# Layer-1 cross-attention: order of the rest tile, six score banks late, a shorter q preparation; denominators spread by transposition

**Profiler page.** The page is one execution under the profiler, slowest core; times in us unless marked ns, Lnnn a source line. Parts: engine busy times, 40 slices in busy tenths (PEclk is TensorE's granted clock), DMA queues, the critical chain, the costliest instruction groups (busy, mean ns, idle before and its releaser), DMA issues.

```text
span 238.4 us, 4396 instructions; the slowest of 8 cores (237.1 to 238.4 us)
## 1 busy us (share of the span) xinstructions
PE 221.5 (93%) x1724; PEld 181.3 (76%) x1724; DVE 133.6 (56%) x326; ACT 119.4 (50%) x247; POOL 38.8 (16%) x62
## 2 busy tenths in 40 slices
PE   7898899999999999889999989999999799999991
PEld 7786688889888879789995775767756599858580
DVE  0279976578587574230428649799910436053534
ACT  3364675746655663537425530166677423036563
POOL 3036840002011040560003009200000000000000
PEclk9999999999999999999999999999999999999997
DMA  5971699920000000214334329910000000000000
GB/s 87 303 184 35 189 353 331 391 108 0 3 0 0 0 3 0 66 29 69 69 64 70 68 54 312 311 48 0 3 3 3 0 4 1 0 3 0 0 0 17
DMA packets 9239, 18.96 MB, mean 80 GB/s; under 512 B 1946, under 2 KB 6402, under 8 KB 8706
## 3 DMA queue, kind: packets, MB, share of 16 engines
q1 hardware_dynamic: 9218, 18.68, 27.5%
HBM read 16.35 MB, written 0.10 MB: 69 GB/s over the span
## 4 chain that ended last, share of the span: by engine, by line
PE 69%; DVE 19%; ACT 4%; DMA 3%; issue 2%; SPq 0%; DVEq 0%; ACTq 0%
PE ps L411 12%; PE ps L502 11%; PE ps L488 7%; PE ps L479 7%; DVE negmin L1339 5%; PE ps L729 4%; PE ps L715 4%; DMA early<-in_wq 3%; DVE wide L1208 3%; PE ps L434 3%; PE ps L851 2%; PE ps L795 2%; PE ps L687 2%; PE ps L566 2%; PE ps L401 2%
## 5 line engine op out<-in xcount | busy, mean ns | idle before, releaser
L967 ACT ACTIVATE pt<-ps 128x384 fp32r<-128x384 f32 (+5 forms) x48 | 24.0, 502 | 25.8 <-PE ps L488 25.4
L502 PE MATMUL ps<-pt,split 128*128 128x384 f32 (+5 forms) x144 | 36.0, 363 | 0.2 <-DVE pt L1229 0.2
L1229 DVE TENSOR_TENSOR pt<-ps,pt 128x384 fp32r<-128x384 f32 (+5 forms) x48 | 27.3, 570 | 12.3 <-ACT pt L967 12.0
L479 PE MATMUL ps<-split,qr 128*128 128x512 f32 (+3 forms) x117 | 32.3, 400 | 1.2 <-DVE split L1182 0.6
L1056 ACT ACTIVATE wide<-ps 128x400 f32<-128x400 f32 (+1 forms) x48 | 21.0, 505 | 20.5 <-PE ps L715 20.4
L1208 DVE CUSTOM_DVE_ANT_0 wide<-ps,bias 128x512 f32<-128x512 f32 (+3 forms) x39 | 24.6, 653 | 6.4 <-PE ps L479 6.4
L502 PEld LDWEIGHTS ps<-pt,split 128*128 128x128 f32 (+1 forms) x144 | 23.9, 189 | 3.9 <-DVE pt L1229 1.5
L1339 DVE TENSOR_REDUCE negmin<-ps 128x1 f32<-128x512 f32 (+5 forms) x42 | 24.9, 647 | 1.9 <-PE ps L687 1.2
L488 PE MATMUL ps<-ident,wide 128*128 128x128 f32 (+1 forms) x156 | 25.0, 273 | 0.7 <-ACT wide L960 0.7
L479 PEld LDWEIGHTS ps<-split,qr 128*128 128x128 f32 (+1 forms) x117 | 19.6, 185 | 5.1 <-issue 1.8
L488 PEld LDWEIGHTS ps<-ident,wide 128*128 128x128 f32 (+1 forms) x156 | 19.3, 137 | 5.3 <-issue 1.4
(11 more groups left out here) (210 smaller groups left out, 334.1 us busy)
## 6 DMA issues: line engine op xcount, KB each, us to landing
early<-in_gu SPq DMA_DIRECT2D x4, 688.0 KB, 9.0
early<-in_w SPq DMA_DIRECT2D x2, 1024.0 KB, 14.4
wqkv<-in_qkv SPq DMA_DIRECT2D x2, 768.0 KB, 16.1
split<-bias SPq DMA_DIRECT2D x32, 45.1 KB
early<-in_down SPq DMA_DIRECT2D x2, 640.0 KB, 11.6
early<-in_wq SPq DMA_DIRECT2D x1, 1024.0 KB, 8.1
early<-in_wo SPq DMA_DIRECT2D x1, 1024.0 KB, 12.3
wgate<-in_wgate SPq DMA_DIRECT2D x2, 512.0 KB, 9.9
```

The source lines that it names most:

```text
L479: last = pe.matmul(dst, w[:, col:col + m], v[:, k0:k1], start=i == 0, stop=i == 2)
L502: last = pe.matmul(ps[:, 6, 0:w], lh[0:kr, c, :], rh[0:kr, tt % RING, 0:w], start=c == 0 and i == 0, stop=c == CHUNKS - 1 and i == 2)
L967: act.activation(pthi[0:kr, tt % RING, 0:w], ps[0:kr, 3 + tt % RING, 0:w], ACT.Copy).then_inc(a["pt_hi"], 1)
L1229: dve.tensor_tensor(ptlo[0:kr, tt % RING, 0:w], ps[0:kr, 3 + tt % RING, 0:w], pthi[0:kr, tt % RING, 0:w].bitcast(FP32), ALU.subtract).then ...
```

**Old kernel.**

| what | value |
|---|---|
| time, median of three runs | 241.57 us |
| the profiled execution's own time | 240.41 us |
| its span, slowest core | 238.4 us |
| granted TensorE clock, all cores | 0.992 to 0.999 |
| PE busy | 221.5 us (93%) |
| DVE busy | 133.6 us (56%) |
| ACT busy | 119.4 us (50%) |
| POOL busy | 38.8 us (16%) |
| 150.40 to 154.50 us: PE / DVE / ACT busy | 3.90 / 2.72 / 0.59 us |
| 162.00 to 172.00 us: PE / DVE / ACT busy | 10.00 / 9.32 / 6.32 us |
| 172.00 to 186.30 us: PE / DVE / ACT busy | 12.77 / 1.93 / 10.21 us |

**Computes.**

```python
def sdpa(q, k, v, causal):
    scale = 1.0 / np.sqrt(q.shape[-1])
    scores = jnp.einsum('bhqd,bhkd->bhqk', q * scale, k)
    ...
    p = jax.nn.softmax(scores.astype(jnp.float32), axis=-1).astype(q.dtype)
    return jnp.einsum('bhqk,bhkd->bhqd', p, v)
...
ci = rms_norm(hidden_states, ln_post_cross_w)
cq = heads(ci @ cq_w, NH, CHD)
ckv = encoder_outputs @ ckv_w
ck, cv = jnp.split(ckv, 2, axis=-1)
ck, cv = (heads(ck, NH, CHD), heads(cv, NH, CHD))
cctx = sdpa(cq, ck, cv, causal=False)
cctx = cctx.transpose(0, 2, 1, 3).reshape(b, l, CC)
hidden_states = hidden_states + cctx @ cdense_w
```

**Modification.** In layer 1, the rest tile (pieces 12 to 14) moves: two of its pieces are issued ahead of the transposition of round 0's maxima, the third right behind it, and VectorE takes the first maximum ahead of adding the transposed maxima. Its maxima get a slot of their own in `negmin3`. The seven filler matmuls around that transposition are dropped. From tile 27 on the score tiles use six banks in turn, the three of the pieces too, where they used three. Round 0 of the query product goes to bank 5 and is prepared from there alone; the other rounds are normalised behind it. In layers 0, 2 and 3 the diagonal is dropped: TensorE transposes the reciprocals, read with stride 0 over 128 columns.

```diff
--- before.py
+++ after.py
@@ -65,6 +65,8 @@
 AHEAD1 = CHUNKS + 3
 STEP1 = 4
 RING1 = 2 * STEP1
+WIDE1 = 27
+REST_SLOT = 2 * QUADS - 1
 MAX_ROW = 3 * CHD1
 FULL1 = QUADS * S // P
 REST1 = QUADS * S - FULL1 * P
@@ -290,8 +291,11 @@
 
         def slot1(n):
             r, u = ROWS1[n // NP]
-            return u if r is None else QUADS * (r % 2) + u
-
+            return REST_SLOT if r is None else QUADS * (r % 2) + u
+
+
+        def bank1(t):
+            return 3 + t % RING if t < WIDE1 else (3 + t - WIDE1) % (2 * RING)
 
         STEPS1 = TILES1 // STEP1
 
@@ -505,13 +509,14 @@
 
             def rb0(k):
 
-                pe.wait_ge(a["diag"], k + 1)
+                s = slot0(k, 0)
+                pe.wait_ge(a["rden"], k + 1)
                 wait(pe, a["rb_sb"], k)
                 if k == 0:
                     pe.wait_ge(cossin_ok, 1)
                 for u, rows in enumerate(UNITS0[k]):
-                    last = pe.matmul(ps[:, 7, u * P:u * P + rows], ones[0:rows, :], diag[0:rows, u, 0:rows],
-                                     start=True, stop=True)
+                    last = pe.transpose(ps[:, 7, u * P:u * P + rows],
+                                        rdn[0:rows, s + u:s + u + 1].to_broadcast([rows, P]), ident[0:rows, 0:rows])
                 last.then_inc(a["rb_mm"], 1)
 
             def c0_heads(ns):
@@ -660,8 +665,9 @@
             pe.wait_ge(gfold, C)
             pe.wait_ge(ev["d1"], 1)
             for r in range(ROUNDS):
-                last = dense(ps[:, 0, r * S:(r + 1) * S], [(wcqs[:, c, r, :], x[:, c, :]) for c in range(C)])
-                if r == 1:
+                last = dense(ps[:, 5 if r == 0 else 4, r * S:(r + 1) * S], [(wcqs[:, c, r, :], x[:, c, :]) for c in range(C)])
+                if r == 0:
+                    last.then_inc(mm["cq"], 1)
                     var(3)
             last.then_inc(mm["cq"], 1)
             b = A1
@@ -710,9 +716,14 @@
                 r, c = divmod(t, CHUNKS)
                 kr, ks = chunk_rows(c), chunk_start(c)
                 if c == 0:
-                    pe.wait_ge(b["q_z"], 2 if r == 0 else r + 3)
-                wait(pe, b["p_exp"], t - RING + 1)
-                pe.matmul(ps[0:kr, 3 + t % RING, 0:QUADS * S], kst[:, r, ks:ks + kr],
+                    pe.wait_ge(b["q_z"], 3 if r == 0 else r + 4)
+                if t < WIDE1 + RING:
+                    wait(pe, b["p_exp"], t - RING + 1)
+                elif t < WIDE1 + 2 * RING:
+                    pe.wait_ge(b["smax"], PIECES1)
+                else:
+                    pe.wait_ge(b["p_exp"], t - 2 * RING + 1)
+                pe.matmul(ps[0:kr, bank1(t), 0:QUADS * S], kst[:, r, ks:ks + kr],
                           qz[:, r, :, :].rearrange("p g q -> p (g q)"), start=True, stop=True).then_inc(b["st_mm"], 1)
 
             def pv1_tile(t):
@@ -740,11 +751,10 @@
             for n in range(CHUNKS):
                 s1_piece(n)
                 keep_warm(1, 3)
-            keep_warm(5, 3)
+            for n in range(CHUNKS, AHEAD1 - 1):
+                s1_piece(n)
             neg1(0)
-            keep_warm(2, 3)
-            for n in range(CHUNKS, AHEAD1):
-                s1_piece(n)
+            s1_piece(AHEAD1 - 1)
             for p_ in range(STEPS1 + 1):
                 if p_ < STEPS1:
                     for i in range(STEP1):
@@ -861,8 +871,8 @@
                 transposes(2)
                 pe.wait_ge(a_["pt_v"], 2)
                 pv(4, 8)
-                pe.wait_ge(a_["diag"], 1)
-                pe.matmul(ps[:, 0, 0:S], ones[0:S, :], diag1, start=True, stop=True).then_inc(a_["rb_mm"], 1)
+                pe.wait_ge(a_["rden"], 1)
+                pe.transpose(ps[:, 0, 0:S], rdn[0:S, 0:1].to_broadcast([S, P]), ident[0:S, 0:S]).then_inc(a_["rb_mm"], 1)
                 pe.wait_ge(a_["pt_a"], 1)
                 pe.wait_ge(a_["pt_v"], 3)
                 pv(8, CHUNKS).then_inc(a_["pv_mm"], 1)
@@ -1053,7 +1063,7 @@
                 kr = chunk_rows(t % CHUNKS)
                 wait(act, b["pv_mm"], t - RING1 + 1)
                 act.wait_ge(b["st_mm"], t + 1)
-                act.activation(pt32[0:kr, t % RING1, 0:QUADS * S], ps[0:kr, 3 + t % RING, 0:QUADS * S], ACT.Exp)\
+                act.activation(pt32[0:kr, t % RING1, 0:QUADS * S], ps[0:kr, bank1(t), 0:QUADS * S], ACT.Exp)\
                    .then_inc(b["p_exp"], 1)
 
             def pv1_out(r):
@@ -1215,7 +1225,7 @@
             def r0den(g):
                 s, e = slot0(g, 0), slot0(g, 0) + len(UNITS0[g])
                 dve.wait_ge(a["p_exp"], unit_index(g, len(UNITS0[g]) - 1) + 1)
-                wait(dve, a["diag"], g)
+                wait(dve, a["rb_mm"], g)
                 last_rows = UNITS0[g][-1]
                 if last_rows < P:
                     dve.reciprocal(rdn[:, s:e - 1], den[:, s:e - 1])
@@ -1320,15 +1330,16 @@
 
             b = A1
             dve.wait_ge(mm["cq"], 1)
-            chain(dve.tensor_tensor(cqs.rearrange("p (r q) -> p r q", r=ROUNDS),
-                                    ps[:, 0, 0:ROUNDS * S].rearrange("p (r q) -> p r q", r=ROUNDS),
-                                    rstd[:, :].unsqueeze(1).to_broadcast([P, ROUNDS, S]), ALU.mult))
-
-            chain(dve.tensor_scalar(qsgn[:, 0:S].bitcast(FP32R), cqs[:, 0:S], q_sign, None, ALU.mult))
+            dve.scalar_tensor_tensor(qsgn[:, 0:S].bitcast(FP32R), ps[:, 5, 0:S], q_sign, rstd[:, :], ALU.mult, ALU.mult)
+            chain(dve.tensor_tensor(cqs[:, 0:S], ps[:, 5, 0:S], rstd[:, :], ALU.mult))
             chain(dve.scalar_tensor_tensor(qfin[:, 0, :], cqs[:, 0:S], q_lo_rows, qsgn[:, 0:S], ALU.mult, ALU.add))
 
             dve.tensor_tensor(qz[:, 0, :, :], qfin[:, 0, :].unsqueeze(1).to_broadcast([P, QUADS, S]),
                               hmask4[:, :].unsqueeze(2).to_broadcast([P, QUADS, S]), ALU.mult).then_inc(b["q_z"], 1)
+            dve.wait_ge(mm["cq"], 2)
+            dve.tensor_tensor(cqs[:, S:ROUNDS * S].rearrange("p (r q) -> p r q", r=ROUNDS - 1),
+                              ps[:, 4, S:ROUNDS * S].rearrange("p (r q) -> p r q", r=ROUNDS - 1),
+                              rstd[:, :].unsqueeze(1).to_broadcast([P, ROUNDS - 1, S]), ALU.mult).then_inc(b["q_z"], 1)
 
             def s1_max(n):
 
@@ -1340,7 +1351,7 @@
                    .then_inc(b["smax"], 1)
                 if r is None and j == NP - 1:
                     dve.wait_ge(b["smax"], n + 1)
-                    dve.tensor_reduce(negs[0:rows, FULL1 + 1, MAX_ROW:MAX_ROW + 1], negmin3[0:rows, u, :], AX.X, ALU.max,
+                    dve.tensor_reduce(negs[0:rows, FULL1 + 1, MAX_ROW:MAX_ROW + 1], negmin3[0:rows, REST_SLOT, :], AX.X, ALU.max,
                                       negate=True).then_inc(b["nmax"], 1)
                 if n in LAST1:
                     first, count = n // NP - u, u + 1
@@ -1374,10 +1385,10 @@
                     dve.wait_ge(b["u_ok"], r)
                     dve.scalar_tensor_tensor(cT, csum[:, r, :], round_rows(r), cT, ALU.mult, ALU.add).then_inc(b["u_ok"], 1)
 
-            for n in range(CHUNKS):
+            for n in range(CHUNKS + 1):
                 s1_max(n)
             neg1_out(0)
-            for n in range(CHUNKS, AHEAD1):
+            for n in range(CHUNKS + 1, AHEAD1):
                 s1_max(n)
             for p_ in range(STEPS1):
                 for i in range(STEP1):
@@ -1442,8 +1453,7 @@
                     dve.tensor_copy(ptm[:, 4 * j * S:4 * (j + 1) * S], ps[:, 3 + j, 0:4 * S]).then_inc(a_["pt_v"], 1)
                 dve.wait_ge(a_["p_exp"], NP)
                 chain(dve.tensor_reduce(den[0:S, 0:1], den3[0:S, :], AX.X, ALU.add))
-                chain(dve.reciprocal(rdn[0:S, 0:1], den[0:S, 0:1]))
-                dve.tensor_scalar(diag1, ident[0:S, 0:S], rdn[0:S, 0:1], None, ALU.mult).then_inc(a_["diag"], 1)
+                dve.reciprocal(rdn[0:S, 0:1], den[0:S, 0:1]).then_inc(a_["rden"], 1)
                 dve.wait_ge(a_["t_mm"], 3)
                 dve.tensor_copy(ptm[0:TAIL, 10 * S:12 * S], ps[0:TAIL, 1, 2 * S:4 * S]).then_inc(a_["pt_v"], 1)
                 dve.wait_ge(a_["rb_sb"], 1)
@@ -1501,16 +1511,6 @@
             pool.tensor_scalar(lm[:, :], vm[:, :], -1.0, 1.0, ALU.mult, ALU.add).then_inc(vm_ok, 1)
 
 
-            for g in range(len(UNITS0)):
-
-                s = slot0(g, 0)
-                wait(pool, a["rb_mm"], g)
-                pool.wait_ge(a["rden"], g + 1)
-                for u, m in enumerate(UNITS0[g]):
-                    last = pool.tensor_scalar(diag[0:m, u, 0:m], ident[0:m, 0:m], rdn[0:m, s + u:s + u + 1], None, ALU.mult)
-                last.then_inc(a["diag"], 1)
-
-
             pool.wait_ge(load["l1att"], 64)
             for c in range(C):
                 pool.tensor_scalar(wcqs[:, c, :, :], wcqs[:, c, :, :], vcol("ln_cross", c), float(np.float32(CHD1 ** -0.5)),
@@ -1533,7 +1533,7 @@
                                    hmask8[:, 4 * (n % 2):4 * (n % 2) + 4].unsqueeze(2).to_broadcast([P, 4, S]), ALU.mult)\
                     .then_inc(kbd_p, 1)
```

(7 more changed lines are left out.)

**Estimate beforehand.** Bound by TensorE in layer 0 and mid-cross, VectorE's maxima at the cross's head, TensorE and ScalarE waiting on each other late. Savings 2.0 + 2.3 + 1.4 + 0.2 = 5.9 us, less about 0.7, gave 236.4 us (235.0 to 238.8).

**Effect.** Change in run time: -2.4%.

The changed kernel is faster: the ratio of its time to the time before is 0.976, 95% interval 0.973 to 0.980, which is about 5.7 us of 241.5 us. Two of its four runs, 256.28 and 251.53 us, were slowed by a lower clock on one die and are left out; the others took 235.05 and 236.46 us. The forecast was 236.4 us with a range of 235.0 to 238.8 us.

The account below looks back on a forecast made before the run.

Parts of the forecast that it names:

- Late steps: Late score tiles of the layer-1 cross: six banks cut a step from 2.28 to about 1.75 us, saving 2.3 us.
- Head: Start of the layer-1 cross: earlier rest pieces fill VectorE's idle 0.70 and 0.60 us, saving about 1.3 us.
- q preparation: Layer-1 query preparation: shorter chained VectorE steps save 0.3 us, the variance product behind one round instead of two 0.4 us.
- Denominators: Spreading by transposes saves 13 x 0.11 = 1.4 us in layer 0, and 0.2 us together in layers 2 and 3.
- The allowance: About 0.7 us taken off the sum, for GpSimd's possibly late queries and late steps close to TensorE's own limit.
- the feared side: Layer-1 head: without seven fillers TensorE's clock falls to 1.2 GHz, giving about 246 us; held unlikely, slower given 0.03.

**Why the prediction was right, and where a step of it was off.**

**The main cause.** Most of the gain, 4.1 of 5.4 us in the traces, lies between the self-attention's residual and the last score tile of the layer-1 cross. The largest single part is the late stretch of score tiles: with three banks each step of four tiles cost 2.28 us, since TensorE waited 0.29 us for ScalarE to empty a bank and ScalarE then waited 0.59 us for the next tile. With the score tiles taking six banks in turn from tile 27 on as the only change, a step cost 1.75 us, the stretch from the first to the last tile 28.13 instead of 30.37 us, and the kernel 0.8% less (ratio 0.992, 0.989 to 0.995).

**Late steps: size right, limit misnamed.** The forecast was 2.3 us at 1.75 us a step, "about what ScalarE needs", with TensorE's own limit named as close. Put in alone, the six banks saved 2.2 us of that stretch. The step turned out to be TensorE's: the chain there has nothing but four tiles in 0.93 us and the 32 products in 0.82 us, 1.75 us together, while four exponentials of ScalarE take 1.72 us (eight in 3.44 us). By these rows more banks or a faster exponential should bring nothing further here; neither was tried.

**Head: size nearly right, with a part given back.** The forecast closed VectorE's two idle gaps, 0.70 us for the transposed maxima and 0.60 us for the first rest piece, 1.3 us. From the first score piece to the first score tile the stretch went from 10.60 to 9.30 us. With only the rest pieces moved ahead of the maxima's transposition and the seven fillers dropped, it took 9.1 us, of which 0.5 us come from two filler matmuls that stood ahead of the rest pieces (with only the fillers dropped it took 10.1 us). So most of the second gap was fillers, and the first did not close fully: 0.23 us of it were left with the reordering alone, 0.44 us in the full change. Then 0.2 us came back in the tiles behind (30.6 against 30.4 us with the reordering alone), because VectorE's maxima came only 1.2 us sooner while the first tile came 1.5 us sooner. The full change shows the same: the six banks alone saved 2.2 us in that stretch, all parts together 2.0 us. The net of the head is thus 1.2 us alone and about 1.1 us in the full change. In the full change, where the first piece comes 0.8 us sooner, about 0.2 us were held up by GpSimd, as the forecast feared. The chain of the changed kernel passes through GpSimd's preparation of the queries of rounds 1 to 3:

```profile
142.84 1.06 POOL big L1538
...
143.98 1.04 POOL rbc L1540
...
145.09 0.84 POOL big L1542
...
146.00 2.48 POOL qr L1546 x3
...
149.06 1.63 PE ps L689 x6
```

These rows and the casts behind them fill 142.84 to 149.02 us, and the rest piece starts at 149.06 us.

**q preparation: right.** The forecast was 0.7 us, from one round of the query product less ahead of the variance and one chained step less on VectorE. The part alone took 0.8 us off the stretch from the self-attention's residual to the first score piece (5.20 to 4.44 us) and 0.3% off the kernel (ratio 0.997, 0.994 to 0.9997).

**Denominators: the term that was mis-sized.** The forecast was 1.4 us in layer 0: spreading a unit of up to 128 query rows took TensorE two passes by the matmul with ones and takes one by transposition, so thirteen units save thirteen passes of 0.11 us, as if every pass dropped stayed a gain. Layer 0 gave 1.05 us: about 0.45 in the first group (where cores differ by more than that), 0.1 and 0.1 in the two middle ones (17.30 to 17.20 and 17.25 to 17.15 us), 0.4 in the last. The price of a pass was right, and the chain rows show it: eight passes of the old form for four units took 0.89 us in group 0, four transposes 0.44 us. What failed is that TensorE was taken for the only limit. In the two middle groups only 0.1 of the 0.34 us could be saved before the exponential of the next group's last unit, 1.49 us on ScalarE in front of an operand copy, became the limit. In a variant that leaves out 932 of that exponential's 1444 columns (0.71 us) these groups took 16.94 and 16.93 us instead of 17.20 and 17.15 us, and the missing 0.2 to 0.3 us a group were there. Layers 2 and 3 saved 0.3 us where 0.2 us was forecast; their chain rows for the spreading went from 0.22 to 0.09 us each. GpSimd's building of the diagonal was off the chain, as forecast: its busy time fell by 8 us, and layer 0 with it only by what TensorE's passes explain.

**The allowance and the feared side.** The sum of the terms was 5.9 us, from which 0.7 us was taken off as a guess, for GpSimd's late queries and for TensorE's own limit in the late steps. The traces give 5.4 us and the ratio 5.7 us, so 0.5 us of the allowance was used by the one and 0.2 us by the other. Its first reason held, with the 0.2 us of GpSimd. Its second took nothing visible (2.2 us of 2.3 with six banks alone). The largest shortfall, 0.35 us in layer 0, had another cause that the forecast didn't name; that the allowance had room for it is luck. The feared fall of TensorE's clock without the seven fillers did not come: with only them dropped, TensorE stood idle for 1.36 us ahead of the transposition, and the granted clock was 1.00 from 150.4 to 172.0 us. The parts tried alone sum to 1.9 + 1.3 + 0.75 + 1.1 = 5.1 us, which agrees with the whole within the intervals of some 0.5 us each; a dependence smaller than that could not be seen in the times, and the stretches show the 0.2 us of GpSimd.

**What to carry to other kernels.**

Where two engines hand tiles to each other through a ring of banks and both show short idle times in every step, look for banks whose first user has finished by then; compare the step with the sum of each engine's own work to see where the gain will stop. A pass dropped from a saturated engine is worth its price only until the next engine's queue takes over, so look at what stands in front of the operand copies on the other engine before multiplying. Times of stretches between fixed instructions, equal to 0.3 us on all eight cores in all but the first, told the parts apart where the ratio of the whole times could not.

**What the runs showed of the hardware.**

A column of reciprocals read with stride 0 as the stationary operand cost nothing extra here. Transposes of fp32 data took 0.11 us each in the chain, whether of the broadcast column (0.44 us for four) or of a full tile (0.44 us for four). The matmul with ones, two instructions of 128 columns, took 0.22 us. The weight loads of the broadcast column had a median of 135 ns, against 140 ns for those of the full tiles and 192 ns for those of the old matmul (last line, of the trace before):

```profile
L518 PEld LDWEIGHTS ps<-ident,rdn x13: 129/135/137, 43.7 to 93.9; 128*128 128x128 f32 x12, 64*128 64x128 f32 x1
L518 PE MATMUL ps<-ident,rdn x13: 266/272/273, 43.9 to 93.9; 128*128 128x128 f32 x12, 64*128 64x64 f32 x1
...
L513 PEld LDWEIGHTS ps<-diag,ones x26: 182/192/192, 42.3 to 93.5; 128*128 128x128 f32 x24, 64*128 64x128 f32 x2
```

The duration of one row, 272 ns, is not what a transpose costs in a row of them. The Trainium skill, "TensorE: Matmul & The Clock Gate", section "Part 4: PE-mode transpose", gives about 275 ns for one bf16 transpose of 128x128 in a kernel's context. The row here, of fp32 data, agrees with that figure, while the chain, at 0.11 us, gives the price that counted here.
